# Full expert tiles moved into the last batch's routing round, and the final stage spread among the remaining tiles

### What does this kernel compute?

```python
x = x + _layernorm(_L0_attn_ref(_layernorm(x), wq, wk, wv, wo))
x = x + _layernorm(_L0_ffn_ref(_layernorm(x), g1, g2, w_down, ..., w_up, router_w, w1, w2, w3))
# in _L0_ffn_ref, after a 16-head attention through a 64-wide bottleneck:
    t = _rmsnorm(x, g2).reshape(-1, D)                       # 4096 rows, D = 128
    probs = jax.nn.softmax(t @ router_w, axis=-1)            # E = 8 experts
    vals, idx = jax.lax.top_k(probs, K)                      # K = 2
    w = vals / jnp.sum(vals, axis=-1, keepdims=True)
    gate = jnp.sum(jax.nn.one_hot(idx, E, dtype=t.dtype) * w[..., None], axis=1)
    hid = jax.nn.silu(jnp.einsum('td,edf->tef', t, w1)) * jnp.einsum('td,edf->tef', t, w3)   # F = 256
    y_e = jnp.einsum('tef,efd->ted', hid, w2)
    y = jnp.einsum('ted,te->td', y_e, gate)
    return res + y.reshape(b, s, D)
```

### Which lines change?

Batches 0 to 3 hold 4096 routed rows, so at least 25 tiles of their rows are full whatever the counts are. Those 25 tiles become their own list: their table is worked out by VectorE in the round of batch 7's stage m ("plan0" to "plan2"), goes through DRAM to one partition, and 24 of them stand between the steps of batch 7's stage f in place of the warm matmuls. The expert weights are loaded one round earlier, into memory that is free by then. The remaining 46 tiles get their table in the round of stage f ("plan3" to "plan6") and run in the order of the batches, so that the results of an early batch are complete before the last tile. The final stage of a batch is cut into pieces (load, add the pair, add the kept rows, statistics, power, centre, scale and add, store), each at a fixed tile step, one batch for every five tiles; what does not fit before tile 71 comes after it. The pair is now added by VectorE, where GpSimd did it. The turned rows of a tile use one PSUM bank in place of two in turn, and so do the results of the first 25 tiles.

```diff
--- before.py
+++ after.py
@@ -191,8 +191,8 @@
...
     "DVE": """
-        m_cut0 m_x1_0 m_shift0 m_x1_1 m_x1_2 m_x1_3 m_x1_4 m_x1_5 f_o1 m_x1_6 m_x1_7 m_x1_8 m_x1_9 m_x1_10
-        m_cut1 m_x2_0 m_shift1 m_x2_1 f_o2 m_x2_2 f_o3 m_x2_3 m_x2_4 m_x2_5 m_x2_6 m_x2_7 f_up m_x2_8 m_x2_9
+        m_cut0 m_x1_0 m_shift0 m_x1_1 m_x1_2 plan0 m_x1_3 m_x1_4 m_x1_5 f_o1 m_x1_6 m_x1_7 m_x1_8 m_x1_9 m_x1_10
+        m_cut1 m_x2_0 m_shift1 m_x2_1 f_o2 m_x2_2 f_o3 m_x2_3 m_x2_4 plan1 plan2 m_x2_5 m_x2_6 m_x2_7 f_up m_x2_8 m_x2_9
         m_x2_10 m_cut2 m_x3_0 f_ms m_shift2 m_x3_1 m_x3_2 m_x3_3 m_x3_4 m_x3_5 m_x3_6 f_logits m_x3_7
         f_route0 f_route1 m_x3_8 f_route2 f_route3 m_o0 m_x3_9 m_x3_10 m_cut3 m_shift3 f_at f_rank f_count""",
...
@@ -205,14 +205,18 @@
 LAST_ORDER = {
     "PE": """
-        f_pv2 f_o1 f_pv3 warm1 f_o2 warm2 f_o3 warm6 f_oT warm2 f_up warm22 f_tT warm4 f_logits warm7 f_rank
-        warm17""",
+        tile f_pv2 tile f_o1 f_pv3 tile f_o2 f_o3 tile f_oT tile f_up tile tile tile f_tT tile f_logits
+        tile tile f_rank tile tile tile tile plan tile tile tile tile tile tile tile tile tile""",
     "ACT": """
-        f_pv2 f_pv3 f_oT f_sq f_tT f_exp""",
+        tile f_pv2 tile f_pv3 tile tile f_oT tile tile f_sq tile tile f_tT tile tile tile f_exp
+        tile tile tile tile tile tile tile tile tile tile tile tile tile""",
     "DVE": """
-        f_o1 f_o2 f_o3 f_up f_ms f_logits f_route0 f_route1 f_route2 f_route3 f_at f_rank f_count""",
+        tile plan3 tile f_o1 tile f_o2 f_o3 tile tile f_up tile f_ms tile tile tile f_logits f_route0 tile
+        f_route1 f_route2 f_route3 f_at f_rank plan4 tile plan5 tile tile tile plan6 tile tile tile tile
+        tile tile tile tile tile tile""",
     "POOL": """
-        f_rs f_t0 f_t1 f_send0 f_send1 f_send2 f_send3 f_send4 f_send5 f_send6 f_send7""",
+        tile tile tile tile tile tile f_rs f_t0 f_t1 tile tile tile tile f_send0 f_send1 f_send2 tile f_send3 f_send4
+        tile f_send5 f_send6 tile f_send7 tile tile tile tile tile tile tile tile tile tile tile tile""",
     "SP": """
         """,
...
+SOON = 4
+EARLY = SOON * NE - (NE - 1)
+LATE = TILES - EARLY
...
+POWS = 5
+PADS_AT = 21
+GROUPS = {0: EARLY, EARLY: 24, EARLY + 24: LATE - 24}
+EARLY_PAD, LATE_PAD = -(-EARLY // 4) * 4, -(-LATE // 4) * 4
...
+ROUND = float(1 << 23)
+FINAL_AT = [41 + 5 * b for b in range(NB - 1)]
+LOAD_AT, SUM_AT, STATS_AT, MEAN_AT, POW_AT, CENTRE_AT, OUT_AT, STORE_AT = 3, 1, 2, 3, 3, 4, 9, 20
+def tiles_before_end_of(b):
+    return EARLY + NE if b < SOON - 1 else NE * (b + 1) + NE - 1
+def due(n, lag):
+    b = (n - lag - FINAL_AT[0]) // 5
+    return b if 0 <= b < NB - 1 and FINAL_AT[b] + lag == n else None
+def left(lag):
+    return [b for b in range(NB) if b == NB - 1 or FINAL_AT[b] + lag > TILES]
 KZ_WORDS = 2 * G * R * T // 2
...
+        kz_words = kz[:, :, :, :, :].rearrange("p a g r t -> p a (g r t)").bitcast(F32)
+        [w13] = carve(kz_words[:, 0, :], [[NE, 2 * F]])
+        [w2_sb] = carve(a_p[:, :, :].rearrange("p t k -> p (t k)"), [[NE, FH, D]])
+        x_rows, x_T, gate_col, pad_f, pad_uf, read_early, read_late = carve(
...
+        yin = [half.rearrange("p (n t d) -> p n t d", n=TOP, t=NT)
+               for flat, count in ((kz_words[:, 1, :], 4),
+                                   (q_rows[:, :, :, :, :, :].rearrange("p a t h s d -> p (a t h s d)").bitcast(F32), 2),
+                                   (qT1[:, :, :, :].rearrange("p a g t -> p (a g t)").bitcast(F32), 2))
+               for half in (flat[:, n * TOP * NT * D:(n + 1) * TOP * NT * D] for n in range(count))]
+        pad_u, soon_u, early_u, late_u = (v.bitcast(U32) for v in (pad_uf, tile_soon, read_early, read_late))
...
+            return enumerate(read_table(eng, table[:, kind, :], at, count, top_value), first)
+        def y_bank(tile):
+            return wide[:, 1, T:T + D] if tile.n < EARLY else small[:, 2 + tile.half, 0:D]
...
-                sp.dma_start(dst, src).then_inc(tables_in, 16)
+            last_exp = G * EXPS - 1
+            sp.wait_ge(wide_full[last_exp % 2], (NB - 2) * (G * EXPS // 2) + last_exp // 2 + CREDIT + 1)
+            sp.dma_start(up_to_sb, up_to).then_inc(tables_in, 16)
...
+            sp.wait_ge(soon_placed, 1)
+            for kind in range(2):
+                sp.dma_start(tile_table[kind].rearrange("(n o) -> n o", o=1), soon_u[0:EARLY, kind:kind + 1])\
+                    .then_inc(soon_out, 16)
+            sp.wait_ge(soon_out, 16 * 2)
+            for kind in range(2):
+                sp.dma_start(early_u[0:1, kind, 0:EARLY], tile_table[kind:kind + 1, :]).then_inc(soon_in, 16)
+            sp.wait_ge(soon_in, 16 * 2)
...
+            def load_results(b, half):
+                if half == 0:
+                    for i in range(BUFS):
+                        sp.wait_ge(y_out[i], 16 * len(range(i, tiles_before_end_of(b), BUFS)))
+                part = slice(half * NT // 2, (half + 1) * NT // 2)
+                for n in range(TOP):
+                    at = n * NTOK + b * T
+                    rows_ = result_rows[at:at + T, :].rearrange("(p t) d -> p t d", t=NT)
+                    sp.dma_start(yin[b][:, n, part, :], rows_[:, part, :]).then_inc(yin_in[b], 16)
+            def store(b, half):
+                rows_ = out[b].rearrange("(t p) d -> p t d", p=P)
+                part = slice(half * NT // 2, (half + 1) * NT // 2)
+                sp.wait_ge(final_out, NT * b + (half + 1) * NT // 2)
+                sp.dma_start(rows_[:, part, :], x1[:, b, part, :]).then_inc(out_done, 16)
+            def batch_step(n):
+                for half in range(2):
+                    if due(n, STORE_AT + half) is not None:
+                        store(due(n, STORE_AT + half), half)
+                    if due(n, LOAD_AT + half) is not None:
+                        load_results(due(n, LOAD_AT + half), half)
+            def body_of_step(s):
+                load_rows(s + 2)
+                batch_step(s.n)
+            def write_pads():
+                sp.wait_ge(pads_done, 1)
+                for e, row in enumerate(read_table(sp, pad_u, 0, NE, NE * REGION - P)):
+                    sp.dma_start(token_rows[bass.ds(row, P), :], padding[e]).then_inc(pad_in, 16)
+            sp.wait_ge(sent, 16 * TOP * NT * SOON)
+            for k in range(EARLY):
+                if k == PADS_AT:
+                    write_pads()
+                tile_step(k, body_of_step, read_rows)
+            sp.wait_ge(tables_done, 1)
             sp.wait_ge(pad_in, 16 * NE)
             sp.wait_ge(spare_in, 16)
...
+            for k in range(EARLY, TILES + 3):
+                tile_step(k, body_of_step, read_rows)
+            loads, stores = (sorted((b, half) for half in range(2) for b in left(lag + half))
+                             for lag in (LOAD_AT, STORE_AT))
+            for b, half in loads[:-2]:
+                load_results(b, half)
+            for b, half in stores[:-6]:
+                store(b, half)
+            for b, half in loads[-2:]:
+                load_results(b, half)
+            for b, half in stores[-6:]:
+                store(b, half)
+            sp.wait_ge(out_done, 16 * 2 * NB)
...
@@ -937,40 +1047,41 @@
...
             def read_experts(first, count):
-                experts.update(enumerate(read_table(pe, expert_u, first, count, NE - 1), first))
+                if first == 0:
+                    pe.wait_ge(soon_in, 16 * 2)
+                    pe.wait_ge(weights_in, 16 * N_WEIGHTS)
+                    for w in range(2):
+                        pe.wait_ge(wide_free[w], CREDIT + NB * G * EXPS // 2)
+                        pe.wait_ge(small_free[w], last_count[w])
+                elif first == EARLY:
+                    pe.wait_ge(tables_done, 1)
+                experts.update(read_tiles(pe, 1, first, count, NE - 1))
+            def turn_plan():
+                for bank in (2, 3):
+                    pe.wait_ge(small_free[bank], last_count[bank])
+                pe.wait_ge(tiles_placed, 1)
+                for n in range(2):
+                    last = pe.transpose(small[0:1, 2, n * P:n * P + LATE], tile_at[0:LATE, n:n + 1], idf[0:LATE, 0:LATE])
+                last.then_inc(tiles_read, 1)
             def turn_rows(tile):
-                if tile.n == 0:
-                    keep_warm(BRIDGE[1])
                 pe.wait_ge(x_in[tile.buf], 16 * (tile.turn + 1))
-                pe.wait_ge(xT_free, tile.n + (E_CREDIT - 1))
-                pe.transpose(wide[:, tile.half, T:T + P], x_rows[:, tile.buf, 0:D], idf[:, :]).then_inc(xT_full, 1)
+                pe.wait_ge(xT_free, tile.n + E_CREDIT)
+                pe.transpose(wide[:, 0, T:T + P], x_rows[:, tile.buf, 0:D], idf[:, :]).then_inc(xT_full, 1)
...
             def down(tile):
                 e = experts[tile.c]
                 pe.wait_ge(hT_free, tile.n + (E_CREDIT + 1))
-                pe.wait_ge(y_free, tile.n + (E_CREDIT - 1))
```

(211 more changed lines are left out.)

186 lines of the change are left out of this document (53 added, 133 removed).

### What does the profiler show before the change?

How to read it: one execution, slowest core, us unless ns; L and a number is a source line. 1 busy time by engine, 2 the same in 40 slices (tenths; PEclk the granted TensorE clock), 3 DMA queues, 4 the chain that set the end, 5 groups by cost and what they waited for, 6 DMA issues and landing times.

```text
span 777.3 us, 15273 instructions
## 1 busy us (share of the span) xinstructions
PE 660.4 (85%) x4861; PEld 394.9 (51%) x4914; DVE 503.1 (65%) x1623; ACT 396.0 (51%) x792; POOL 355.9 (46%) x398
## 2 busy tenths in 40 slices
PE   7976899999899799899989988979879799999900
PEld 3434456466466456546646644545534366666600
DVE  7465866968968677786876876766715144444456
ACT  3243376566476467456646635544521265655515
POOL 4150290391582566349147351640134155555565
PEclk9999799999999999999989999999989999999955
DMA  6101001001001000000100100100025332322163
GB/s 179 43 0 28 1 1 29 1 1 31 27 1 28 29 2 21 29 8 1 35 22 1 28 30 2 29 28 2 1 87 142 71 82 77 82 76 72 51 240 94
DMA packets 38008, 33.27 MB, mean 43 GB/s; under 512 B 6384, under 2 KB 33072, under 8 KB 37920
## 3 DMA queue, kind: packets, MB, share of 16 engines
q1 hardware_dynamic: 33616, 23.39, 11.3%
q0 software_dynamic: 4320, 8.92, 3.5%
HBM read 17.09 MB, written 12.01 MB: 37 GB/s over the span
## 4 chain that ended last, share of the span: by engine, by line
PE 51%; DVE 19%; POOL 14%; issue 9%; ACT 3%; SPq 2%; DMA 2%; another core or an unknown queue 1%; DVEq 0%; POOLq 0%; ACTq 0%
PE wide L979 8%; PE small L803 6%; PE small L758 5%; DVE nmax L1268 5%; PE wide L778 5%; PE small L995 4%; PE small L790 3%; PE small L820 3%; PE small L762 2%; PE small L849 2%; PE wide L733 2%; PE wide L783 2%; PE small L986 2%; POOL k_rows L1181 2%; DVE a_st L1249 2%
## 5 line engine op out<-in xcount | busy, mean ns | idle before, releaser
L1268 DVE TENSOR_REDUCE nmax<-small 128x1 f32<-128x512 f32 (+3 forms) x352 | 217.0, 637 | 66.2 <-PE small L762 46.9
L1077 ACT ACTIVATE pT<-wide 128x1024 f32<-128x1024 f32 x160 | 159.2, 1021 | 72.0 <-PE wide L783 57.5
L758 PE MATMUL small<-kz,qT 128*128 128x256 bf16 (+3 forms) x503 | 123.1, 306 | 22.1 <-DVE nmax L1268 15.4
L1197 POOL DMA_INDIRECT token_rows<-m_row,place_u x64 | 63.0, 984 | 122.3 <-DVE place_u L1473 85.7
L778 PE MATMUL wide<-qT,kz 128*128 128x384 bf16 (+3 forms) x492 | 95.4, 306 | 9.4 <-DVE qT L1414 7.6
L1215 POOL DMA_INDIRECT result_rows<-pT,dest x71 | 68.0, 957 | 67.8 <-issue 38.4
L803 PE MATMUL small<-pT,v_pad 128*5 128x512 f32 (+3 forms) x1024 | 82.0, 461 | 5.3 <-issue 5.3
L762 PE MATMUL small<-future_sb,idb 128*128 128x128 bf16 (+2 forms) x328 | 78.1, 238 | 0.6
L979 PE MATMUL wide<-kz,pT 128*128 x142 | 74.7, 608 | 1.4 <-ACT pT L1110 1.3
L758 PEld LDWEIGHTS small<-kz,qT 128*128 128x128 bf16 x512 | 43.9, 99 | 56.1 <-DVE nmax L1268 30.0
L1528 DVE TENSOR_TENSOR pT<-pT,wide 128x256 f32<-128x256 f32 x71 | 29.9, 421 | 61.2 <-ACT pT L1116 55.3
(11 more groups left out here) (200 smaller groups left out, 1248.4 us busy)
## 6 DMA issues: line engine op xcount, KB each, us to landing
pT<-token_rows SPq DMA_DIRECT2D x71, 65.0 KB
kz<-k_all SPq DMA_DIRECT2D x32, 128.0 KB, 2.4
kz<-result_rows SPq DMA_DIRECT2D x16, 256.0 KB, 5.5
x<-L_attn_x SPq DMA_DIRECT2D x8, 256.0 KB, 3.6
kz<-L_ffn_w SPq DMA_DIRECT2D x2, 1024.0 KB, 6.9
out<-x SPq DMA_DIRECT2D x8, 256.0 KB, 2.2
result_rows<-pT,dest POOLq DMA_INDIRECT x71
token_rows<-m_row,place_u POOLq DMA_INDIRECT x64
```

Of the source, the lines that this page charges most:

```text
L758: pe.matmul(bank[:, at:at + keys], qT1[:, m.parity, g, tile * P:(tile + 1) * P], kz[:, m.parity, g, r, 0:keys], start=(r == r0), stop=Fals ...
L1077: act.activation(pT[:, g % 2, s, :], wide[:, w % 2, :], ACT.Exp, scale=SCALE_B)\
L1197: pool.indirect_dma_start(token_rows[:, :], bass.IndirectOffsetOnAxis(ap=place_u[:, n, t:t + 1], axis=0), m_row[:, n, t, :], None).then_in ...
L1268: ins = dve.tensor_reduce(nmax[:, tile, g * R + r0:g * R + r0 + heads], bank[:, 0:heads * (tile + 1) * P].rearrange("p (h k) -> p h k", h= ...
```

### What were the times without the change?

| What | us |
|---|---|
| Median of 3 runs | 778.48 |
| The profiled execution, its own time | 779.29 |
| The profiled execution, its span | 777.3 |
| TensorE busy (share of span) | 660.4 (85%) |
| VectorE busy | 503.1 (65%) |
| ScalarE busy | 396.0 (51%) |
| GpSimd busy | 355.9 (46%) |
| Span's part 740 to 777.3: TensorE busy | 0 |

### What happened to the run time?

Change in run time: -3.1%.

The changed kernel takes 754.08 us (median of 4 runs, 751.38 to 754.68) where the kernel before takes 778.32 us in the same runs: ratio 0.9687, 95% interval 0.9654 to 0.9721. It is 24 us faster, where 43 us were forecast, and its time lies above the forecast's range (720 to 751 us).

What follows compares the result with a forecast made beforehand. Tiles bound by TensorE at 1.64 us each. From 568.6 us, 6 for the first table, 60 for early tiles and routing, 75 and 5 for the other 46 tiles, 18 at the end: span 733, plus 2 gives 735 us; range 720 to 751.

Steps and rivals of the forecast that it cites:

- the 60 us for the early tiles in the routing round: Batch 7's last routing round, to tile 25: 41 us of tiles, about 11 us of TensorE work, some 8 us of stalls.
- 8 us of stalls by VectorE's routing: Early tiles in the last round: routing on VectorE, in order with the tiles' gating, stalls them some 8 us.
- The tables in the round before: First table's small dependent VectorE operations, in a round where VectorE's maxima are on the chain: about 6 us more.
- The final stage among the tiles: Late tiles: the final stage's pieces fit mostly into VectorE's 0.83 us gaps; 46 tiles take 75 us, plus 5 more.
- The end: After the last scatter: two batches and a third's end remain; the last one's chain takes about 18 us, not 37.

### Why was the prediction wrong in size?

The forecast was 735 us, with 720 to 751 as its range; 754.1 us were measured. The direction and the way of the gain were right. Two steps of the sum were not: the 60 us for the early tiles in the routing round, which took 75.2, and the drain behind the last tile's matmul, which the sum left out and which took 8.1 us.

**The main cause.** The gain was 24 us and not 43, above all because TensorE's completions reached the other engines up to 8.7 us late in the last routing round, while GpSimd issued eleven indirect DMAs back to back (eight scatters of batch 7's rows with three of the tiles' results between them, one every 1.26 us). VectorE waited 8.5 us for a matmul that the trace shows as ended. Of the 19 us between forecast and measurement this hold and the half clock behind it make some 10, the missing drain 8. With the eight scatters issued twice VectorE's waits grew to 20.3 us and the kernel took 761.7 us; with small pauses between the eight and 19 scatters of results left out, so that in that round none followed another directly, no such wait was left, the 25 tiles took 11.4 us less (56.9 in place of 68.3), and the kernel took 741.7 us, inside the forecast's range. (By the ratios to the kernel before that is 9 us less than the changed kernel, by the medians 12.) The rival, that the reading and storing of the padding rows or the density of the interleaved work did it, fell: the padding ran without a hold beside it where the eight scatters were paused and where they ended 17 us ahead of it, doubling only GpSimd's scatters lengthened the hold, and holds of 2.9 to 3.6 us stand in the earlier rounds, which have no tiles, beside five or six scatters in a row. The prediction's sum had no term for what GpSimd's scatters, moved beside the tiles, do to the other engines. On which link the completions are held, and whether GpSimd's issuing or the transfers that it starts hold them, no run here shows; nor why eight scatters in a row are followed by 3.3 us in one place and by 0.2 us in another.

The Trainium skill, Perfetto Trace Analysis, "Summary: the profiler window per engine type", says that the profiler gives TensorE's instructions an estimated end. The trace fits that: the product shown as ended at 615.75 us was released to VectorE at 624.46. By that rule alone a matmul's end in a timeline is no proof that its reader could start.

**The early tiles and the routing, forecast as 60 us to tile 25.** It is 75.2. The prediction added 41 us for 25 tiles, 11 us for the round's own matmuls and 8 us of stalls by VectorE's routing. The last was well sized: from tile 9 to tile 12 the steps take 11.8 us where three steps of 1.64 take 4.9, so the routing cost 6.9. Missing was the hold of 8.7 us at tile 14, and with it the half clock behind it (0.5 granted from 619.9 to 630.1 us, the step to tile 15 takes 3.2 us). Also missing was a slow beginning: 6.9 us from the start of the stage to the first tile's hidden, and 4.9 to the second, with a first product of 4.0 us, mostly at half clock (0.5 granted from 575.5 to 578.9), and a hold of 1.8 us behind it, at the end of the scatters of batch 6 (569.8 to 579.8).

**What the overlap is worth.** With the tiles behind the ranking and the old warm matmuls back, the kernel took 759.8 us: the interleaving brings 6 us by itself. The wait for tables and padding, 18 us of chain ahead of the first tile before, did vanish, but the tiles that then ran beside the scatters took 68.3 us to tile 25's hidden matmul where the same 25 steps took 42.8 before. What was gained there was mostly given back.

**The tables in the round before, forecast as 6 us.** Right in kind and nearly in size. VectorE's small dependent operations run from 539.3 to 543.2 us between two maxima that TensorE waits for, and shift them by 3.9; then the clock halves (0.5 granted from 544.8 to 551.6) and the maxima are 6.9 us late. The stage's last exponentials are 5.9 us late, and its last round starts 4.1 us late. (The timeline of VectorE after, 530 to 552 us:)

```profile
539.33 0.18 DVE L1645 TENSOR_TENSOR a_kT_sb<-a_kT_sb 128x32 f32<-128x32 f32 x1
...
542.93 0.21 DVE L1697 TENSOR_REDUCE a_xT_sb<-a_xT_sb 128x8 f32<-128x32 f32 x1
543.18 0.55 DVE L1397 TENSOR_REDUCE nmax<-small 128x1 f32<-128x384 f32 x1
```

**The final stage among the tiles, forecast to fit into VectorE's gaps of 0.83 us.** Right. The 45 steps from tile 25 to tile 70 take 80.7 us against 77.8 before, although VectorE is busy for 54.9 of the 81 us from 648 to 729. With all pieces behind the last tile the kernel took 768.1 us, so their place is worth 14 to 16 us: the largest single part of the gain.

**The end, forecast as 18 us behind the last scatter.** It is 15.7. But the sum went from the last tile's matmul straight to the last scatter's issue, and that drain, 5.4 us before and 8.1 us after, stood in no term. It is the second error: 8 us that no term held.

So 733 us plus some 15 us in the round of the early tiles, 8 us of drain and 1 us in the late tiles, less 2 us each at the beginning of that round and at the end, give the span of 752.4.

### What carries over to other kernels?

An engine that is half idle on average can still hold up the others in a burst: when work is moved beside a burst of indirect DMAs, look at whether they come back to back and what else runs then, and give the burst either pauses with nothing queued behind it or a stretch in which nobody waits for TensorE. (The first worked here only with 19 scatters left out; the second is how the kernel before has it, where batch 7's eight scatters run from 595.4 to 605.5 us with no tile beside them, and was not tried as a change.) Where two loads share one issuing engine, pauses alone only move the burst: the eight paused scatters let results pile up, and the kernel got no faster (758.0 us). In a sum of stages, write down the drain between the last matmul and the last store as a term of its own.

### What did the runs show of the hardware?

- Completions of TensorE's matmuls were held while GpSimd issued indirect DMAs back to back. In the kernel after the hold is 2.9 us with 5 in a row, 3.4 to 3.6 us with 6, 3.8 and 1.8 us with 8, 8.7 us with 11; in the kernel before it is 3.3 us (568.0 to 571.3) beside the 8 of batch 6; with 20 it is 8.6 and 10.4 us. In the kernel after the last held update comes 0.8 to 2.7 us after the burst's last DMA. With one every 1.64 us, the tiles' own pace, none was held between 640 and 697 us; with one every 2.3 us and no others between, none either.
- The held updates then came 0.03 to 0.05 us apart (624.46, 624.49, 624.54, 624.58) for matmuls that take over a microsecond, so the matmuls themselves seem to have been over.
- In the late tiles of both kernels, from about 700 us on, shorter holds of 1.1 to 2.6 us stand beside bursts of three or four scatters of results. Each such burst begins 2.3 to 3.3 us before the shown end of the first matmul that is held. Whether a hold in turn gathers the results of the next burst was not tried.
